# A recommendation tower: dense parts ahead of the writes, weights split through PSUM, last reads on three queues

### What is the reference?

```python
e = jnp.stack([tbl_0[ids[:, 0]], ..., tbl_25[ids[:, 25]]], axis=1)      # (2048, 26, 128)
combined = jnp.concatenate([dense[:, None, :], e], axis=1)
inter = jnp.einsum('bfd,bgd->bfg', combined, combined)[:, TRIU_I, TRIU_J]  # 351 pairs
h = jnp.concatenate([dense, inter, dense], axis=1)                      # 607
h = jnp.maximum(h @ W_top1 + b_top1, 0.0)                               # 512
h = jnp.maximum(h @ W_top2 + b_top2, 0.0)                               # 256
y = h @ W_top3                                                          # 1
```

### What does the change do?

- ScalarE splits all four weight pieces right after the first picks of phase 0. Each piece has a buffer of its own (that of one of the first four tables) instead of two shared ones.
- The low halves of the weights are no longer taken from the buffer: ScalarE copies each of six blocks to one of two PSUM banks, and VectorE subtracts from there. The first picks of phase 1 and the first layer wait for all six.
- VectorE's list in phase 0 is put into another order: one-hots alternate with tables' splits, the first tile's products come ahead of the next phase's one-hots.
- In every phase ScalarE's part of the dense columns comes ahead of its two writes of products.
- The last phase's reads of all three chunks are dealt to the queues of SyncE, ScalarE and GpSimd, where before SyncE read chunks 0 and 1, and ScalarE and GpSimd chunk 2.
- In the last layers 48 matmuls of a 16-bit identity, whose result nobody reads, come between the dense part and the pairs.

```diff
--- before.py
+++ after.py
@@ -73,7 +73,7 @@
 
 def raw_of(i):
 
-    return i % RAWS if i < NX else (i - NX) % 2
+    return i if i < NX else i - NX
 
 
 def users_before(i):
@@ -102,11 +102,19 @@
 
 
 LAST_BY_GPSIMD = 4
+LAST_BY_SYNC = [(0, 4), (0, 4), (LAST_BY_GPSIMD, 10)]
+LAST_BY_SCALAR = [(4, None), (4, None), (10, None)]
 
 
 def made_by_vector(e):
 
     return e + 1 - max(0, (e - entry(0, *BY_SCALAR)) // (NK * VQ))
+
+
+
+BLOCKS = [1, 2, 1, 2]
+FIRST_BLOCK = [sum(BLOCKS[:i]) for i in range(4)]
+NBLOCKS = sum(BLOCKS)
 
 
 def reads_of(chunk):
@@ -207,6 +215,8 @@
         s_lo_half = sem("s_lo_half")
         s_last_hi = sem("s_last_hi")
         s_last_in = sem("s_last_in")
+        s_weights_ps = sem("s_weights_ps")
+        s_weights_lo = sem("s_weights_lo")
         s_eaten = sem("s_eaten")
         s_picked = sem("s_picked")
         s_tr = sem("s_tr")
@@ -245,11 +255,22 @@
             if i < NX:
                 return [(buf[0:VP], table[0:VP, i, HI, :], table[0:VP, i, LO, :])]
             if i == NX + 3:
-                src = buf.rearrange("p (k j m) -> p k m j", k=M1, m=M2)
-                return [(src, w2[:, HI], w2[:, LO])]
+                return [(buf[:, a * H1:(a + 1) * H1].rearrange("p (k j m) -> p k m j", k=2, m=M2),
+                         w2[:, HI, 2 * a:2 * a + 2], w2[:, LO, 2 * a:2 * a + 2]) for a in range(2)]
             blocks = [[(0, P)], [(1, K1[0]), (2, K1[1])], [(3, K1[2])]][i - NX]
             return [(buf[0:rows, a * H1:(a + 1) * H1].rearrange("p (j m) -> p m j", m=M1),
                      w1[0:rows, HI, k], w1[0:rows, LO, k]) for a, (k, rows) in enumerate(blocks)]
+
+        def weight_block(b):
+
+            i = max(k for k in range(4) if FIRST_BLOCK[k] <= b)
+            a = b - FIRST_BLOCK[i]
+            rows = [[P], [K1[0], K1[1]], [K1[2]], [P, P]][i][a]
+            src, hi, lo = pieces(NX + i)[a]
+            bank = ps[0:rows, b % 2, 0:H1]
+            as_lo = (bank.rearrange("p (k j m) -> p k m j", k=2, m=M2) if i == 3 else
+                     bank.rearrange("p (j m) -> p m j", m=M1))
+            return NX + i, raw(NX + i)[0:rows, a * H1:(a + 1) * H1], bank, as_lo, hi, lo
 
         def empty_batch(engine, copy, T, b):
             i = T * NB + b
@@ -369,8 +390,8 @@
                     for chunk in range(3):
                         read_pairs(sp, n, chunk)
                 else:
-                    read_pairs(sp, n, 0)
-                    read_pairs(sp, n, 1)
+                    for chunk in range(3):
+                        read_pairs(sp, n, chunk, *LAST_BY_SYNC[chunk])
             sp.wait_ge(s_y, PHASES)
             to = out.rearrange("(g p t) o -> p g (t o)", p=4, t=TILES)
             for p in range(2):
@@ -417,6 +438,8 @@
                     last = nc.tensor.matmul(ps[:, 5, g * P:(g + 1) * P], ident16[:], ident16[:], start=True, stop=True)
 
             def pick(n, k):
+                if n == 1 and k == 0:
+                    pe.wait_ge(s_weights_lo, NBLOCKS)
                 if n > 0 and k == 0:
                     pe.wait_ge(s_h1_lo, M1 * (n - 1))
                     if n > 1:
@@ -483,7 +506,7 @@
                     pe.wait_ge(s_picked, min(n + 1, PHASES - 1) * NK + 1)
                     pe.wait_ge(s_dense_lo, n + 1)
                     if n == 0:
-                        pe.wait_ge(s_lo, PIECES)
+                        pe.wait_ge(s_weights_lo, NBLOCKS)
                 for m in ms:
                     layer(h1_half(n, m), w1[:, :, 0, m, :], dense_t[:], True, False)
                     for k in range(3):
@@ -503,6 +526,9 @@
                         q = m - PRODUCT_BANK
                         pe.wait_ge(s_prod[q % 2 == 0], quarters_done(TILES - 1, q))
                     layer(h1_half(n, m), w1[:, :, 0, m, :], dense_t[:], True, False)
+
+                for _ in range(48):
+                    nc.tensor.matmul(ps_tr[:, 1, 0:P], ident16[:], ident16[:], start=True, stop=True)
                 for k in range(3):
                     pe.wait_ge(s_pairs_lo, 3 * n + k + 1)
                     for m in range(M1):
@@ -594,10 +620,6 @@
                                             vocab_f[0:VP, q:q + 1], None, ALU.is_equal).then_inc(s_onehot, 1)
 
             def split_piece(i):
-                if i == NX:
-                    dve.wait_ge(s_raw[raw_of(i)], 16 * raw_loads(i))
-                    nc.vector.tensor_tensor(raw(i)[:, 0:H1], raw(i)[:, 0:H1], raw(i)[:, H1:2 * H1],
-                                            ALU.add).then_inc(s_sum, 1)
                 dve.wait_ge(s_hi, i + 1)
                 if FIRST_VIA_PSUM <= i < NX:
                     for h in range(2):
@@ -610,6 +632,17 @@
                 for src, hi, lo in pieces(i):
                     last = nc.vector.tensor_tensor(lo, src, hi.bitcast(F32), ALU.subtract)
                 last.then_inc(s_lo, 1)
+
+            def add_dense_weights():
+                dve.wait_ge(s_raw[raw_of(NX)], 16 * raw_loads(NX))
+                nc.vector.tensor_tensor(raw(NX)[:, 0:H1], raw(NX)[:, 0:H1], raw(NX)[:, H1:2 * H1],
+                                        ALU.add).then_inc(s_sum, 1)
+
+            def low_weights(b):
+                i, _, _, src, hi, lo = weight_block(b)
+                dve.wait_ge(s_hi, i + 1)
+                dve.wait_ge(s_weights_ps, b + 1)
+                nc.vector.tensor_tensor(lo, src, hi.bitcast(F32), ALU.subtract).then_inc(s_weights_lo, 1)
 
             def low_pairs(n, ks):
                 for k in ks:
@@ -656,44 +689,47 @@
             split_piece(4)
             for n in range(PHASES):
                 T0, T1 = TP * n, TP * n + 1
-                one_hot(n, 0, range(OH, VQ))
                 if n == 0:
-                    split_piece(5)
-                    split_piece(6)
-                    one_hot(0, 1, range(0, 1))
-                    split_piece(7)
-                    split_piece(8)
-                    split_piece(9)
-                one_hot(n, 1, [q for q in range(n == 0, 6) if n == 0 or (1, q) != BY_SCALAR])
-                if n > 0:
-                    low_pairs(n - 1, range(2))
-                one_hot(n, 1, range(6, VQ))
-                if n == 0:
-                    split_piece(10)
-                    split_piece(11)
-                else:
-                    low_pairs(n - 1, range(2, 3))
-                if n + 1 < PHASES:
-                    one_hot(n + 1, 0, range(0, 1))
-                if n > 0:
-                    low_h1(n - 1, 0)
-                    low_h1(n - 1, 1)
-                if n + 1 < PHASES:
-                    one_hot(n + 1, 0, range(1, 2))
-                if n > 0:
-                    low_h1(n - 1, 2)
-                    low_h1(n - 1, 3)
-                empty_products(dve, copy, V, T0, 1)
-                empty_products(dve, copy, V, T0, 3)
-                if n + 1 < PHASES:
-                    one_hot(n + 1, 0, range(2, OH))
-                if n == 0:
-                    split_piece(12)
-                    split_piece(13)
-                    dve.wait_ge(s_lo, PIECES)
+                    for q in range(OH, VQ):
+                        one_hot(0, 0, range(q, q + 1))
+                        split_piece(q + 1)
+                    for i in range(VQ + 1, NX):
+                        split_piece(i)
+                    one_hot(0, 1, range(2))
+                    add_dense_weights()
+                    one_hot(0, 1, range(2, VQ))
+                    low_weights(0)
+                    low_weights(1)
+                    empty_products(dve, copy, V, T0, 1)
+                    empty_products(dve, copy, V, T0, 3)
+                    low_weights(2)
+                    low_weights(3)
+                    one_hot(1, 0, range(2))
+                    low_weights(4)
+                    low_weights(5)
+                    dve.wait_ge(s_weights_lo, NBLOCKS)
                     nc.vector.memset(pairs_t[96:K1[1], HI, 1, :].bitcast(F32), 1.0).then_inc(s_ones, 1)
                     nc.vector.memset(pairs_t[96:K1[1], LO, 1, :].bitcast(F32), 0.0).then_inc(s_ones, 1)
                     dve.wait_ge(s_ones, 2)
+                    one_hot(1, 0, range(2, OH))
+                else:
+                    one_hot(n, 0, range(OH, VQ))
+                    one_hot(n, 1, [q for q in range(6) if (1, q) != BY_SCALAR])
+                    low_pairs(n - 1, range(2))
+                    one_hot(n, 1, range(6, VQ))
+                    low_pairs(n - 1, range(2, 3))
+                    if n + 1 < PHASES:
+                        one_hot(n + 1, 0, range(0, 1))
+                    low_h1(n - 1, 0)
+                    low_h1(n - 1, 1)
+                    if n + 1 < PHASES:
+                        one_hot(n + 1, 0, range(1, 2))
+                    low_h1(n - 1, 2)
+                    low_h1(n - 1, 3)
+                    empty_products(dve, copy, V, T0, 1)
+                    empty_products(dve, copy, V, T0, 3)
+                    if n + 1 < PHASES:
+                        one_hot(n + 1, 0, range(2, OH))
```

(26 more changed lines are left out.)

### What does the profiler show before the change?

The page is one execution under the profiler, slowest core; times in us unless marked ns, Lnnn a source line. Parts: engine busy times, 40 slices in busy tenths (PEclk is TensorE's granted clock), DMA queues, the critical chain, the costliest instruction groups (busy, mean ns, idle before and its releaser), DMA issues.

```text
span 392.6 us, 9963 instructions
## 1 busy us (share of the span) xinstructions
PE 346.1 (88%) x4266; PEld 328.0 (84%) x4266; DVE 243.7 (62%) x276; ACT 157.4 (40%) x283; POOL 249.6 (64%) x267
## 2 busy tenths in 40 slices
PE   3285968599999999999999999999999999999566
PEld 2184957599998999899999999899989999999566
DVE  2978936696629854795459572975479445941212
ACT  5738075142534155234514353424423541444201
POOL 5777777777777777777777777775777576000010
PEclk9998879999999999999999999999999999999858
DMA  8992253443134333434334324441342333100120
GB/s 233 276 248 83 54 156 113 121 90 122 51 109 111 74 113 97 110 72 122 97 105 84 119 73 108 95 126 48 97 119 64 109 96 100 30 0 30 47 37 1
DMA packets 41692, 38.64 MB, mean 98 GB/s; under 512 B 30776, under 2 KB 33006, under 8 KB 41648
## 3 DMA queue, kind: packets, MB, share of 16 engines
q1 hardware_dynamic: 31815, 19.67, 18.7%
q0 software_dynamic: 8320, 16.85, 16.4%
q10 hardware_dynamic: 1513, 1.50, 1.2%
HBM read 32.39 MB, written 5.59 MB: 97 GB/s over the span
## 4 chain that ended last, share of the span: by engine, by line
PE 45%; DVE 38%; issue 4%; DMA 4%; ACT 4%; ACTq 2%; SPq 1%; DVEq 0%
DVE onehot L592 32%; PE ps L477 18%; PE ps L470 12%; PE ps_tr L456 7%; PE ps L439 6%; PE ps L532 2%; ACTq L299 2%; DMA ids_wide<-ids_scratch 2%; DMA raw_a<-in_tbl_dram 1%; DVE prod L271 1%; ACT ps_tr L734 1%; DVE dense_t L631 1%; ACT table L727 1%; DVE pairs_t L618 1%; DVE table L606 1%
## 5 line engine op out<-in xcount | busy, mean ns | idle before, releaser
L393 POOL DMA_INDIRECT arrived<-in_tbl_dram,ids_all x256 | 246.4, 963 | 84.1 <-issue 77.3
L592 DVE TENSOR_SCALAR onehot<-ids_wide,vocab_f 125x1280 fp32r<-125x1280 f16 x121 | 179.3, 1536 | 32.6 <-DMA ids_wide<-ids_scratch 30.7
L439 PE MATMUL ps<-onehot,table 125*128 125x256 f32 x1280 | 174.8, 292 | 27.0 <-DVE onehot L592 13.9
L439 PEld LDWEIGHTS ps<-onehot,table 125*128 125x128 f32 x1280 | 161.4, 194 | 39.4 <-DVE onehot L592 23.1
L470 PE MATMUL ps<-cols 128*52 128x52 f32 x2048 | 55.6, 215 | 1.2 <-ACT cols L260 1.2
L470 PEld LDWEIGHTS ps<-cols 128*52 128x52 f32 x2048 | 52.7, 130 | 3.8 <-ACT cols L260 1.8
L260 ACT COPY cols<-ps_tr 128x384 f32<-128x384 f32 (+1 forms) x80 | 42.8, 583 | 21.9 <-PE ps_tr L456 21.9
L271 DVE COPY prod<-ps 116x416 f32<-116x416 f32 x32 | 18.7, 591 | 44.0 <-PE ps L470 37.3
L477 PE MATMUL ps<-pairs_t,w 120*128 120x256 f32 (+1 forms) x288 | 42.1, 296 | 3.1 <-DVE pairs_t L708 3.1
L456 PE MATMUL ps_tr<-ident,arrived 128*128 128x128 f32 x272 | 39.5, 281 | 3.7 <-ACT cols L260 3.6
L477 PEld LDWEIGHTS ps<-pairs_t,w 120*128 120x128 f32 (+1 forms) x288 | 39.3, 205 | 3.4 <-DVE pairs_t L708 3.4
(11 more groups left out here) (49 smaller groups left out, 127.7 us busy)
## 6 DMA issues: line engine op xcount, KB each, us to landing
ids_wide<-ids_scratch SPq DMA_DIRECT2D x7, 640.0 KB
arrived<-in_tbl_dram,ids_all POOLq DMA_INDIRECT x256
z_scratch<-prod SPq DMA_DIRECT2D x48, 84.5 KB
raw_c<-in_tbl_dram SPq DMA_DIRECT2D x6, 448.0 KB
z_scratch<-prod ACTq DMA_DIRECT2D x16, 84.5 KB
arrived<-in_r_dense_features_dram SPq DMA_DIRECT2D x16, 64.0 KB
raw_a<-in_tbl_dram SPq DMA_DIRECT2D x2, 448.0 KB
raw_d<-in_tbl_dram SPq DMA_DIRECT2D x2, 448.0 KB
```

What stands on the lines that cost most here:

```text
L393: pool.indirect_dma_start(arrived[:, T % RING, a, :], None, tables[f], bass.IndirectOffsetOnAxis(ids_all[:, T, f:f + 1], 0)).then_inc(s_ro ...
L439: last = nc.tensor.matmul(group_half(k, x), table[0:VP, FIRST_OF[k] + x, part, q * D:(q + 1) * D], onehot[0:VP, e % OH, x, 0:NS], start=(q ...
L592: nc.vector.tensor_scalar(onehot[0:VP, e % OH, 0:count, 0:NS], ids_wide[0:VP, FIRST_OF[k]:FIRST_OF[k] + count, :], vocab_f[0:VP, q:q + 1], ...
```

### How long did it take before?

| | |
|---|---|
| time, median of 3 (lowest to highest) | 392.5 us (392.35 to 393.34) |
| profiled execution: its own time | 394.41 us |
| profiled execution: span | 392.6 us |
| mean granted TensorE clock | 0.963 of full speed |
| busy: TensorE matmuls, weight loads | 346.1 us (88%), 328.0 us (84%) |
| busy: VectorE, ScalarE, GpSimd | 243.7 us (62%), 157.4 us (40%), 249.6 us (64%) |
| chain that ended last, by engine | PE 45%, DVE 38%, issue 4%, DMA 4%, ACT 4%, ACTq 2% |
| largest lines of the chain | one-hots L592 32%, layers L477 18%, pair products L470 12%, turns L456 7%, picks L439 6% |

### What was expected?

It took GpSimd's gathers as a near bound, at most 24 us ahead of the last tile's turn. Terms 14 + 7 + 2.5 would give 369; with 1.5 allowed for waiting, 370.5 us, between 365 and 378 in 8 of 10 cases.

### Did it help?

Faster: a run takes 6.7% less time than it did.

The kernel takes 366.56 us (median of 4, 366.26 to 366.9) where that before took 392.92 in the same comparison (median of 4, 392.35 to 393.98): 26.4 us less, a ratio of 0.9326 (95% interval 0.9303 to 0.935).

The account below looks back on a forecast made before the run.

Parts of the forecast that it names:

- its largest term: Starts of seven phases: VectorE starting earlier gives back some 2 us each, about 14 us in all.
- an allowance that nothing asked for: Added to the forecast time: 1.5 us for some waiting on rows or on the pairs' reads.
- The main cause: At a phase's end: VectorE idles 2.50 us behind ScalarE's writes and cast; the cast moved ahead starts it up to 2.5 us earlier.
- so some 2 us of a phase can be given back: Each phase's start: VectorE starts up to 2.5 us earlier, giving back some 2 us; seven phases, about 14 us.
- The first phase, 7 us: Before the second phase: earlier load of ids_wide and products ahead of one-hots, estimated at 7 us less.
- The cause named first: First phase: ids_wide load issued only at 55.92 behind weight loads; own buffers free that queue; part of 7 us.
- The cause named second: First phase: products, copied at 65.12 behind one-hots waiting for the load, go ahead of them; part of 7 us.
- fall where ScalarE and VectorE have room: First phase: the weights' copies through PSUM fit where both engines have room; no separate size given.
- The tail, 2 to 3 us: At the end: earlier first reads and matmuls that keep TensorE running save 2 to 3 us, summed as 2.5.
- matmuls that keep TensorE running: At the end, where 36 matmuls take 7.28 us: with earlier first reads, 2 to 3 us less.
- The bound by GpSimd: Gathers run without pause until 332.05; last tile's turn not much before 335, so at most 24 us ahead of it.
- The way to the other side: PSUM staging holds second phase's picks, ScalarE's copies delay first-phase batches, pairs' reads close phases: about 395 us; slower 0.03.

### Why was the prediction right, and where it was too careful?

It forecast 370.5 us, 365 to 378, faster; 366.56 was measured. The main mechanism and the direction held. The gain was under-sized, in its largest term and by an allowance that nothing asked for.

- The main cause. The forecast said that VectorE's idle time at a phase's end delays the one-hots that TensorE waits for, and that the cast ahead of ScalarE's two writes takes it away. So it was: that one line moved, in the kernel before, brought 391.98 to 375.5 us, and put back in the kernel after it cost 18.6 us. That it is VectorE's wait, and not something on ScalarE, was shown with ScalarE left alone: with only VectorE's half of the dense columns moved behind its next four one-hots the kernel took 381.39 us, so 10.6 of the 16.5 us came with no change on ScalarE. Of the 5.9 us that were missing the trace shows 3.5: the ring of four one-hots was full at first (0.78 us of waiting), and the half's 0.69 us then fell between one-hots, instead of into that wait.
- The step that was mis-sized: "so some 2 us of a phase can be given back", 14 us for seven phases. It measured 2.38 us in each of six periods and 3.4 in phase 1, where the two writes and the cast behind them had held VectorE longer (3.3 us): 17.7 us. TensorE's picks of phase 7 had taken 22.08 us (325.90 to 347.98) and take 19.77 (303.61 to 323.38) in one piece, so that nearly all of the 2.38 came back in the picks; the forecast's own numbers, 2.50 us of VectorE's idle time and 22 less 19.3 of TensorE's, had said as much before it rounded them down to 2.
- The first phase, 7 us: 6.9 in the traces. The 7 was an estimate that the forecast did not work out, so that it came so near is partly luck. The cause named first held: the load of the next ids stood behind weights that waited for buffers. With that load alone made late again, at 57.15 us, the kernel took 370.37, 3.8 more, and the phase's last products came 3.9 us later. The cause named second, products ahead of the next phase's one-hots, carries nothing once the load is early: with two of these one-hots put ahead of the products again it took 366.95. The other 3.0 us of the 6.9 can be read off two traces that both have a late load, the kernel before and the run just told: in the latter the load landed at 60.99 us, not 62.09, and from there to the last product VectorE needed 8.9 us, not 10.8, since tile 0's product copies (1.0 us) and a part of the weight splits (1.2 us left, not 2.1) were done ahead of it. So behind a late load the new order is likely worth something; no run shows it alone. The forecast's step that the copies through PSUM "fall where ScalarE and VectorE have room" did not hold for ScalarE: with the load early its copies stand in the chain of waits, twice 1.01 us. What they cost was not measured, since no run leaves them out.
- The tail, 2 to 3 us: 3.3. From the end of the last pair products to the first matmul on the last pairs it takes 7.96 us, was 9.98: three reads have to be issued on the chain ahead of the one that is waited for, not six, at 0.32 to 0.46 us each, which makes 1.25 us; and that read lands after 1.87 us, not 2.64, for a reason that was not tested. The last 60 matmuls on pairs and hidden values take 9.01 us, were 10.23. The forecast's "matmuls that keep TensorE running" could not be shown to matter: without them these 60 take 9.66 us in the trace, but the kernel took 366.97 us for 366.56, which the runs do not resolve.
- The bound by GpSimd was misread. The forecast had GpSimd's gathers run without pause until 332.05, so that the last tile's turn could not come much before 335 and at most 24 us could go ahead of it. But they had paused: 4.8 us in two waits for TensorE's turns, which free the ring of three tiles. With the turns earlier those are 0.3 us, the last gather ends on GpSimd at 327.42 (347.83 less 20.41 idle), and the turn comes 6.7 us later, at 334.16, behind TensorE's own earlier work. It moved by 24.6 us. So the 1.5 us allowed for waiting on rows or pairs was not needed.
- The way to the other side, that the staging in PSUM would hold the second phase's picks: the last weight block is split at 61.30 and the picks start at 63.16, held by products' copies; the picks lost nothing by it.

The terms come to 27.9 us in the profiled spans and 26.4 in the medians, since the profiled execution of the kernel before took 394.41 us, 1.5 more than the median; the forecast's sum was 23.5, and 22 with the allowance.

### What carries over to other kernels?

An engine that is busy 62% of the time can still set the pace, if its short wait stands in front of what another engine needs: look at what ends its idle time there, and move the producer's step ahead of whatever that engine issues at leisure (here two DMA writes). Take the size of such a gain from the idle time in front of the step, and bound it by the other engine's length when nothing is late. Before a steady engine is taken as a floor, subtract the waits that the slow path itself puts on it.

### What did the hardware show that was not expected?

The same load of 640 KB took 6.17 us from issue to landing before, issued at 55.92 just behind the last weights' loads, and 3.84 us issued at 57.15 with no load of weights just ahead of it; in the kernel after the seven loads of this kind take 3.8 to 4.5 us. That it shares the transfer with the loads ahead of it was not measured by itself.

Where the weights' elements are read with a stride, the price depends on the memory. Groups of VectorE and ScalarE by line with shapes kept apart (line, engine, operation, out<-in, shapes, count | busy us, mean ns); first of the kernel before:

```profile
L611 DVE TENSOR_TENSOR w<-raw_a,w 120x512 fp32r<-120x512 f32 x2 | 2.1, 1068 | 0.9 <-ACT w L727 0.9
```

Then of the kernel after:

```profile
L628 DVE TENSOR_TENSOR table<-ps_tr,table 125x512 fp32r<-125x512 f32 x16 | 10.2, 682 | 1.0 <-ACT ps_tr L770 0.8
...
L645 DVE TENSOR_TENSOR w<-ps,w 120x512 fp32r<-120x512 f32 x2 | 1.4, 680 | 0.0
...
L763 ACT CAST table<-raw_a 125x1024 fp32r<-125x1024 f32 x2 | 2.1, 1050 | 0.9 <-DMA raw_a<-in_tbl_dram 0.9
L763 ACT CAST w<-raw_d 128x512 fp32r<-128x512 f32 x2 | 1.2, 651 | 0.0
...
L763 ACT CAST w<-raw_a 128x512 fp32r<-128x512 f32 x1 | 1.1, 1136 | 2.2 <-DVE raw_a L638 2.2
```

VectorE's split of 512 elements a partition, read in steps of four, took 1068 ns from SBUF and 680 from PSUM. ScalarE's casts from SBUF show the step itself: 1136 ns for 512 elements in steps of four (raw_a), 651 in steps of two (raw_d), 1050 for 1024 contiguous ones. The Trainium skill, "SBUF — State Buffer", the note on SBUF "cachelines", says that the memory has lines of 16 bytes and that an access to a new line costs extra, two hits on a line being needed to hide it; the casts agree, since a step of four fp32 elements meets a new line each time and a step of two meets each line twice. The same note gives PSUM lines of 8 bytes and has non-contiguous patterns there slow down matmuls; VectorE pays nothing like it here, with 680 ns for its steps of four and 682 for 512 contiguous elements of a table read from PSUM.

The granted clock from the last pair products to the end, a mean over its two levels of 1.2 and 2.4 GHz, was 0.69 before, where TensorE had waited 4.00 us for the dense part and 3.11 us for the last pairs. In the kernel after it was 0.92, with waits of 1.37 and 2.25 us and the 48 spare matmuls between them, and 0.79 without these, where TensorE waited 5.03 us for the last pairs. The Trainium skill, "TensorE: Matmul & The Clock Gate", Part 1, says that "the default state is throttled, and activity releases the throttle"; the traces agree in the clock. The time did not follow by a resolved amount (366.56 us with the spare matmuls, 366.97 without): a part of what the slower matmuls took fell into the wait for the reads of the third chunk, which was ready only at 355.4 us in both traces.
